# Score products on 64 rows into two banks, queries as two masked copies, and another order of VectorE's work in a stage

## The diff under test

The 64 rows of a half of the partitions (two head pairs of four) are contracted alone: product u reads partitions 64u to 64u+63 of queries and keys and writes bank u, for two sequences at a time. The queries are therefore stored as two full-width copies, with the odd or the even head pairs multiplied by zero, all by ScalarE; `qexp`, its memset and VectorE's share of the query copies are gone. A bank now holds one half of the heads of two sequences, so that the mask is added with other access patterns and the attention-value products wait for the transposes of both banks. TensorE's list issues the scores of two sequences at a time at three places behind the start, and VectorE's list is put in a regular order.

```diff
-        qexp = sb("qexp", [P, KT, BS, PAIRS, S])
+        qsel = sb("qsel", [P, KT, BS, 2, S])
@@ TensorE
-            def scores(n, l, b, s):
-                if s >= 2:
-                    wait(pe, masked, BS * n + s - 1)
-                bank = bank_s[s % 2]
-                for j in range(KT):
-                    for u in range(2):
-                        pp = 2 * j + u
-                        mm = pe.matmul(bank[:, pp * P:(pp + 1) * P].rearrange("p (e k) -> p e k", e=2), qexp[:, j, s, 2 * u:2 * u + 2, :].rearrange("p a q -> p (a q)"),
-                                       kpar[:, j, :, s * S:(s + 1) * S], start=True, stop=True)
-                mm.then_inc(scores_done, 1)
+            def scores(n, l, b, g):
...
+                    wait(pe, masked, BS * n + 2 * g)
+                for s in (2 * g, 2 * g + 1):
+                    for j in range(KT):
+                        for u in range(2):
+                            r, at, last = slice(u * S, (u + 1) * S), (s % 2 * KT + j) * P, s % 2 == 1 and j == KT - 1
+                            mm = pe.matmul(bank_s[u][:, at:at + P].rearrange("p (e k) -> p e k", e=2), qsel[r, j, s, :, :].rearrange("p a q -> p (a q)"),
+                                           kpar[r, j, :, s * S:(s + 1) * S], start=True, stop=True)
+                            if last:
+                                mm.then_inc(scores_done, 1)
@@ pv
-                wait(pe, probsT_ready, BS * n + s + 1)
+                wait(pe, probsT_ready, BS * n + s // 2 * 2 + 2)
@@ TensorE's list
                 for g in range(1, BS // 2):
-                    if g == 1 or (st.mlp and g == 3):
-                        scores(n, l, b, 2 * g)
-                    if st.mlp and g == 1:
-                        up(m, lm, 4)
-                    if g == 1 or st.mlp:
-                        scores(n, l, b, 2 * g + 1)
+                    if g == 1:
+                        scores(n, l, b, 1)
+                        if st.mlp:
+                            up(m, lm, 4)
...
-                    if g == 1 or (g == 2 and not st.mlp):
-                        scores(n, l, b, 2 * g + 2)
+                    if g < 3:
+                        scores(n, l, b, g + 1)
...
@@ VectorE: queries() is gone; the list
-                for g in range(1, BS // 2):
-                    if g == 1 or (st.mlp and g == 3):
-                        shift(n, l, b, 2 * g)
-                    if g == 1 or st.mlp:
-                        shift(n, l, b, 2 * g + 1)
-                    divide(n, 2 * g - 2)
-                    divide(n, 2 * g - 1)
-                    if g == 1 or (g == 2 and not st.mlp):
-                        shift(n, l, b, 2 * g + 2)
-                    if g < 3 and not st.mlp:
-                        finish_tiles(g - 1)
-                        shift(n, l, b, 2 * g + 3)
-                    if g == 2 and st.nxt and not st.late:
-                        stats_a(*st.nxt)
-                    if g == 3 and st.nxt and not st.late:
-                        normalise_a(*st.nxt, m if st.mlp else -1, (0,))
-                    if g == 3 or st.mlp:
-                        finish_tiles(g - 1)
+                for g in range(1, BS // 2 + 1):
+                    if g < BS // 2:
+                        shift(n, l, b, 2 * g)
+                        shift(n, l, b, 2 * g + 1)
+                    elif st.nxt and not st.late:
+                        modulate_a(*st.nxt, m)
+                    divide(n, 2 * g - 2)
+                    divide(n, 2 * g - 1)
+                    if st.mlp and g > 1:
+                        finish_mlp_tile(g - 2)
+                    rest_attnT(n, 2 * g - 2)
+                    rest_attnT(n, 2 * g - 1)
+                    meanwhile(g)
+                    add_projection(n, l, b, g - 1)
+                    if not both_l0:
+                        tile_stats_m(n, l, b, g - 1)
+                    afterwards(g)
@@ meanwhile(g): g 2: statistics of the next input, tiles 0 to 2; g 3: normalise tiles 0 to 2;
@@               g 4: xm_lo of the next stage, variances_m of tiles 0 to 2
@@ afterwards(g): g 2: statistics of tile 3, both variances; g 3: normalise tile 3, pad_mask;
@@                g 4: variances_m of tile 3, the last MLP tile
@@ ScalarE, queries
-                for pr in (0, 1, 2):
-                    r = slice(32 * pr, 32 * pr + 32)
-                    bias = 0.0 if l == 0 else cols[r, COLS["bq"][0] + j:COLS["bq"][0] + j + 1]
-                    act.activation(qexp[r, j, :, pr, :], q_bank[j][r, :].rearrange("p (s q) -> p s q", q=S), ACT.Identity, bias=bias).then_inc(q_act, 1)
+                for x, name in enumerate(("pair0", "pair1")):
+                    bias = 0.0 if l == 0 else bq_par[:, 2 * j + x:2 * j + x + 1]
+                    act.activation(qsel[:, j, :, x, :], q_bank[j][:, :].rearrange("p (s q) -> p s q", q=S), ACT.Identity, bias=bias, scale=col(name)).then_inc(q_act, 1)
```

More of the change, by code:

```diff
@@ L128, in build @@
         bk_par = sb("bk_par", [P, 2])
+        bq_par = sb("bq_par", [P, 2 * KT])
         half_neg = sb("half_neg", [P, NT])
@@ L221, in build @@
         qk_done, v_done = sem("qk_done"), sem("v_done")
-        q_act, q_dve, k_act, k_dve = sem("q_by_act"), sem("q_by_dve"), sem("k_by_act"), sem("k_by_dve")
+        q_act, k_act, k_dve = sem("q_by_act"), sem("k_by_act"), sem("k_by_dve")
         v_act, v_dve = sem("v_by_act"), sem("v_by_dve")
@@ L400, in qkv @@
                     if t == 2:
-                        wait(pe, q_act, 6 * n + 3)
-                        wait(pe, q_dve, 2 * n + 1)
+                        wait(pe, q_act, 4 * n + 2)
                     if t == 3:
@@ L405, in qkv @@
                     split_products(v_at[t], lambda k, w, x: xm[x][:, k, t * P:(t + 1) * P], lambda k, w, x: wqkv[l][w][:, k, 2 * D:3 * D]).then_inc(v_done, 1)
-            def scores(n, l, b, s):
-                if s == 0:
-                    wait(pe, q_act, 6 * n + 6)
-                    wait(pe, q_dve, 2 * n + 2)
+            def scores(n, l, b, g):
+                if g == 0:
+                    wait(pe, q_act, 4 * n + 4)
                     wait(pe, k_act, 2 * n + 2)
                     wait(pe, k_dve, 2 * n + 2)
-                if s >= 2:
-                    wait(pe, masked, BS * n + s - 1)
-                bank = bank_s[s % 2]
-                for j in range(KT):
-                    for u in range(2):
-                        pp = 2 * j + u
-                        mm = pe.matmul(bank[:, pp * P:(pp + 1) * P].rearrange("p (e k) -> p e k", e=2), qexp[:, j, s, 2 * u:2 * u + 2, :].rearrange("p a q -> p (a q)"),
-                                       kpar[:, j, :, s * S:(s + 1) * S], start=True, stop=True)
-                mm.then_inc(scores_done, 1)
@@ L424, in probs_transposes @@
[L424 to L428, removed]
-                else:
-                    wait(pe, probsT_ready, BS * n + s - 1)
-                for pp in range(PP):
-                    mm = pe.transpose(bank_t[s % 2][:, pp * P:(pp + 1) * P], probs[:, s % 4, pp * P:(pp + 1) * P], ident[:, :])
+                else:
+                    wait(pe, masked, BS * n + 2 * g)
@@ L433, in probs_transposes @@
+            def probs_transposes(n, x):
+                wait(pe, probs_ready, BS * n + x + 1)
+                if x < 2:
+                    wait(pe, v_act, 8 * n + 6 + 2 * x)
+                    wait(pe, v_dve, 8 * n + 6 + 2 * x)
+                else:
+                    wait(pe, probsT_ready, BS * n + x - 1)
+                for i in range(4):
+                    mm = pe.transpose(bank_t[x % 2][:, i * P:(i + 1) * P], probs[:, x % 4, i * P:(i + 1) * P], ident[:, :])
                 mm.then_inc(probsT_done, 1)
@@ L447, in pv @@
                     for a in range(2):
-                        mm = pe.matmul(bank_o[s % 2][a * S:(a + 1) * S, pp * VW:(pp + 1) * VW], probsT[:, s % 2, pp * P + a * S:pp * P + (a + 1) * S], vals[:, s, pp, a, :], start=True, stop=True)
+                        mm = pe.matmul(bank_o[s % 2][a * S:(a + 1) * S, pp * VW:(pp + 1) * VW], probsT[:, pp % 2, (s % 2 * KT + pp // 2) * P + a * S:(s % 2 * KT + pp // 2) * P + (a + 1) * S], vals[:, s, pp, a, :], start=True, stop=True)
                 mm.then_inc(pv_done, 1)
@@ L534, in step @@
                         mods_m0_and_gates()
-                        pe.wait_ge(zeroed, 4)
+                        pe.wait_ge(zeroed, 3)
                 if st.mlp:
@@ L544, in step @@
                     return
-                for s in (0, 1):
-                    scores(n, l, b, s)
+                scores(n, l, b, 0)
                 if isinstance(n, int) and n == 0:
@@ L582, in step @@
                         down(m, lm, bm, 2, 6, MC)
-                    if g < 3 and not st.mlp:
-                        scores(n, l, b, 2 * g + 3)
                     project(n, l, g - 1)
@@ L737, in pad_mask, with shift @@
                 dve.tensor_scalar(pad_bf[:, :], pad_u8[:, :], MASKED, None, ALU.mult).then_inc(pad_ready, 1)
[L739 to L743, removed]
```

(81 more changed lines are left out.)

2 lines of the change are left out of this document (removed), and 1 row of the table COLS.

## What the kernel has to compute

```python
def attention(x, wq, wk, wv, masked):          # both layers, scale = 16 ** -0.5
    q, k, v = split_heads(x @ wq + bq, x @ wk + bk, x @ wv + bv)
    scores = where(masked, -inf, einsum("bhqd,bhkd->bhqk", q, k) * scale)
    return einsum("bhqk,bhkd->bhqd", softmax(scores), v)

def block(x, cond):
    x = x + gate_a(cond) * (attention(modulate(layernorm(x), cond)) @ wproj + bproj)
    return x + gate_m(cond) * (gelu(modulate(layernorm(x), cond) @ w1 + b1) @ w2 + b2)
```

## The kernel as it stood

| | before |
|---|---|
| median of three runs | 1003.28 us (1003.26 to 1003.47) |
| the profiled execution: own time, span | 1006.29 us, 1004.5 us |
| TensorE busy (matmul) | 932.0 us, 93% |
| VectorE busy | 792.5 us, 79% |
| ScalarE busy | 507.3 us, 51% |
| GpSimd busy | 225.7 us, 22% |
| score products (L420), 1024 matmul records | 131.6 us, 276 ns each |
| chain that ended last | PE 56%, DVE 25%, issue 12%, ACT 5% |
| mean granted TensorE clock | 0.978 |

### One profiled run, no edit

The page is one execution under the profiler, slowest core; times in us unless marked ns, Lnnn a source line. Parts: engine busy times, 40 slices in busy tenths (PEclk is TensorE's granted clock), DMA queues, the critical chain, the costliest instruction groups (busy, mean ns, idle before and its releaser), DMA issues.

```text
span 1004.5 us, 18804 instructions
## 1 busy us (share of the span) xinstructions
PE 932.0 (93%) x6992; PEld 789.8 (79%) x6992; DVE 792.5 (79%) x1898; ACT 507.3 (51%) x925; POOL 225.7 (22%) x277
## 2 busy tenths in 40 slices
PE   6848969999999999999999999999999999988978
PEld 5847858888878787878878887888878888776867
DVE  5889677796978879797887979798897969777650
ACT  3436427355563736456463645547373555615531
POOL 4337022040401204040220404031040403002010
PEclk9979989999999999999999999999999999997979
DMA  8511010010200002010110102010020000000000
GB/s 294 145 43 43 1 43 1 2 24 1 64 1 10 15 2 64 1 25 1 42 23 2 25 1 64 1 25 2 1 64 1 25 1 25 1 2 1 1 22 22
DMA packets 24410, 28.37 MB, mean 28 GB/s; under 512 B 1856, under 2 KB 22080, under 8 KB 24320
## 3 DMA queue, kind: packets, MB, share of 16 engines
q1 hardware_dynamic: 24320, 27.18, 9.6%
HBM read 22.85 MB, written 4.33 MB: 27 GB/s over the span
## 4 chain that ended last, share of the span: by engine, by line
PE 56%; DVE 25%; issue 12%; ACT 5%; POOL 1%; DMA 1%; DVEq 0%; SPq 0%; POOLq 0%; ACTq 0%
PE bank_l L485 16%; PE bank_l L370 15%; PE bank_o L370 5%; PE bank_s L420 4%; DVE row_max L749 3%; DVE probs L747 3%; PE bank_o L448 3%; PE bank_t L370 3%; DVE xn L638 3%; PE bank_t L432 3%; PE bank_s L370 2%; DVE tmp_mod L655 2%; DVE xm_lo L669 2%; DVE tmp_mod L649 2%; ACT L1034 2%
## 5 line engine op out<-in xcount | busy, mean ns | idle before, releaser
L485 PE MATMUL bank_l<-w,hid 128*128 128x256 f32 x960 | 234.5, 384 | 0.0
L485 PEld LDWEIGHTS bank_l<-w,hid 128*128 128x128 f32 x960 | 172.3, 191 | 19.6
L1013 ACT ACTIVATE probsT<-bank_t 128x512 f32<-128x512 f32 x128 | 69.6, 595 | 135.8 <-PE bank_t L432 135.8
L420 PE MATMUL bank_s<-kpar,qexp 128*128 128x128 f32 x1024 | 131.6, 276 | 0.0
L420 PEld LDWEIGHTS bank_s<-kpar,qexp 128*128 128x128 f32 x1024 | 124.5, 191 | 3.7 <-issue 0.4
L1034 ACT ACTIVATE hid<-bank_l,cols 128x512 f32<-128x512 f32 x128 | 86.5, 687 | 79.6 <-PE bank_l L370 79.2
L370 PE MATMUL bank_l<-xm_hi,w_hi 128*128 128x512 f32 x256 | 110.2, 430 | 11.9 <-ACT hid L1034 7.6
L1122 POOL TENSOR_TENSOR rstd_a<-ve_a,half_neg 128x3 f32<-128x3 f32 (+1 forms) x32 | 22.1, 705 | 421.7 <-DVE ve_a L632 421.7
L370 PE MATMUL bank_l<-xm_hi,w_lo 128*128 128x512 f32 x256 | 102.2, 399 | 0.0
L1008 ACT ACTIVATE probs<-probs 128x512 f32<-128x512 f32 x128 | 77.4, 627 | 42.3 <-DVE probs L751 40.1
L370 PE MATMUL bank_l<-xm_lo,w_hi 128*128 128x512 f32 x256 | 82.8, 405 | 11.8 <-DVE xm_lo L669 11.6
(11 more groups left out here) (146 smaller groups left out, 1859.3 us busy)
## 6 DMA issues: line engine op xcount, KB each, us to landing
gate_a<-gate_table SPq DMA_DIRECT2D x16, 256.0 KB, 5.7
gate_m<-gate_table SPq DMA_DIRECT2D x16, 256.0 KB, 4.3
x_in<-in_x SPq DMA_DIRECT2D x7, 512.0 KB, 5.5
out<-x_attn SPq DMA_DIRECT2D x7, 512.0 KB, 3.3
w<-in_w SPq DMA_DIRECT2D x2, 1024.0 KB, 10.8
hid<-in_w SPq DMA_DIRECT2D x3, 512.0 KB, 3.5
hid<-in_wada SPq DMA_DIRECT2D x1, 1024.0 KB, 7.4
hid<-in_wqkv SPq DMA_DIRECT2D x2, 384.0 KB, 5.8
```

The source lines that it names most:

```text
L420: mm = pe.matmul(bank[:, pp * P:(pp + 1) * P].rearrange("p (e k) -> p e k", e=2), qexp[:, j, s, 2 * u:2 * u + 2, :].rearrange("p a q -> p ...
L485: mm = pe.matmul(bank[:, 0:D], hid[:, c, t * P:(t + 1) * P], w2[l][:, c, :], start=(c == 0), stop=(c == MC - 1))
L1013: act.activation(probsT[:, s % 2, :], bank_t[s % 2][:, :], ACT.Copy).then_inc(probsT_ready, 1)
```

## On the chip

The kernel now needs 1.9% more time.

The change made the kernel slower: a median of 1022.29 us against 1003.38 us, ratio 1.0194 with a 95% interval of 1.0169 to 1.0220. The forecast was 1001 us in a range of 982 to 1018 us.

What follows compares the result with a forecast made beforehand. TensorE seemed the limit (93% busy), but VectorE holds it at fixed points of a stage. A gain of 0.85 us a stage against losses of 0.5 or 1.0 us gave about minus 2 us: 1001 us, range 982 to 1018.

Steps and rivals of the forecast that it cites:

- Pairs on different rows might run side by side: Score products on TensorE: if a pair's halves overlap, a stage's four blocks shrink from about 7 to about 3.5 us; doubted.
- The shorter products do not move the end: TensorE: the first two score blocks stand ahead of waits others end (xm_lo, a GELU); the fourth only replaces one.
- A gain of 0.85 us a stage as VectorE loses its query copies: VectorE: its two query copies (0.76 us for one) vanish, and keys can start some 0.85 us earlier.
- A loss of 0.5 us a stage with layer-1 and 1.0 us with layer-0 attention: VectorE behind add_projection 1: statistics and variances delay the second shifts 0.45 to 0.75 us; normalising the last tile adds more.
- The sum: Gain against loss over the stages: minus 0.35 us in eight, plus 0.15 us in seven, about minus 2 us.
- The way to the other side: Score pairs run one after the other, the moved block costs 0.9 us a stage, end near 1015 us; slower: chance 0.38.

Runs made afterwards that it cites:

- the 980.3 us kernel: The changed kernel with all statistics and variances ahead of add_projection 1, and GpSimd's residual additions held back until four masks are added: 980.3 us, ratio 0.9771 to before.

## Afterwards

### Why the prediction was wrong

The forecast was minus 2 us and the outcome plus 19 us. The main cause of the outcome is TensorE's clock. The change makes TensorE's work shorter and part of VectorE's way longer, so TensorE waits at two places of a stage, for xm_lo and for attn_n, and behind many of these waits the granted clock falls to half: behind 13 of 22 in the eleven stages in the middle, with 0.60 and 0.62 on average over the 4 and 4.5 us that follow. Unread products put into these waits brought the clock from 0.952 back to 0.978 and the time from 1022.3 to 1007.5 us, 14.8 of the 18.9 us lost. A second, smaller cause is the price of VectorE's new order in the stages with layer-0 attention: 1.4 us each, where the forecast had 0.15.

Point by point:

- **Pairs on different rows might run side by side: right.** A block of sixteen score records went from 1.92 to 1.10 us. With neighbours on the same rows a block takes 1.71 instead of 1.16 us. The forecast's sizes were a little off: four blocks of 1.92 us are 7.7 us a stage, not 7, and became 4.4 us. The Trainium skill, "TensorE: Matmul & The Clock Gate", section "Part 3: Packing small matmuls — row/col tiling", says that products on different groups of rows run at the same time; the trace agrees.
- **The shorter products do not move the end: right, and short of the truth.** I held time saved ahead of a wait to be worth nothing. Here it was worth less than nothing: with VectorE's list left in its old order and the new products alone, the kernel took 1020.1 us at clock 0.943, and 1000.9 us once the waits were filled.
- **A gain of 0.85 us a stage as VectorE loses its query copies: right in the middle of a stage, not at its end.** In a layer-1 stage the products with xm_lo begin 13.41 us behind its start instead of 14.12 us, and the later up product that waits for a GELU 26.38 instead of 27.14 us, 0.71 and 0.76 us earlier. But with VectorE's old order and the waits filled, whole stages took 57.4 and 57.6 us instead of 57.5 and 58.2 us: 0.1 us less with layer 0 and 0.6 us less with layer 1.
- **A loss of 0.5 us a stage with layer-1 and 1.0 us with layer-0 attention, late in it, 11 us in all: right in kind, too small with layer 0.** VectorE's new order alone, with the old products and copies, cost 14.0 us, at an unchanged clock: 0.7 us a layer-1 stage and 1.5 us a layer-0 stage. In the changed kernel the shift behind add_projection 1 starts 0.30 us later in a layer-1 and 0.75 us later in a layer-0 stage; 0.45 to 0.75 us was the estimate. Moving one tile's statistics and the variances back ahead of add_projection 1 took 21.3 us off the changed kernel.
- **The sum: here two terms failed.** It set gain against loss at minus 0.35 us in a layer-1 stage and plus 0.15 us in a layer-0 stage, at a constant clock. Where the clock does not fall, the changed products and order give minus 0.4 us (57.8 instead of 58.2 us, with the waits filled) and plus 1.4 us (58.9 instead of 57.5 us, with and without filled waits). The layer-0 term was thus about 1.25 us too small, close to 9 us in seven stages. The other term was left out altogether, and it is the larger: the time lost to the lower clock. Each fall made a stage 1.1 to 1.8 us longer, and in the eleven middle stages, which together took 24.6 us more than before, all but 6.5 us went away when the waits were filled: 18 us for 13 falls. TensorE waited 36.6 us for attn_n instead of 7.9 us, and a wait with a fall behind it cost more than its own length.
- **The way to the other side, that pairs run one after the other and the end lies at 1015 us:** the number was near, the mechanism was not. With products on the same rows put behind one another the kernel took only 5.8 us more than the changed one.

Of the 13 falls, nine stand behind the waits for attn_n and four behind those for xm_lo; the two places were not filled apart. Why one wait of a given length is followed by a fall and the next is not, the runs do not show.

### What to carry to other kernels

When a change shortens the busiest engine's work ahead of a wait, price the wait that it makes on TensorE with the clock: look at the records behind the longest waits for doubled durations, count them, and compare stages with and without them. The span times the granted clock shows quickly that there is something to look for, but it is a bound and not the price. Put shortened work and its consumer's schedule together: against the kernel before, the new products cost 17 us when they were dropped into the old order. With the shifts in VectorE's own idle time and GpSimd's residual additions held back until the layer norm was done, the kernel took 954.7 us, against 985.8 us for the kernel before with GpSimd's additions held back and nothing else changed. So products and order together were then worth 31 us, and the rest of the way down from 1003 us is GpSimd's. An operation that takes two lengths at two places, 830 and 406 ns here, can be the sign of another engine beside it; moving that engine's work away is the test.

### What the runs showed of the hardware

- Two float32 products on different halves of the rows, into different banks, overlap: 1.10 instead of 1.92 us for sixteen records that each last 285 ns instead of 276. Ordered so that neighbours share rows, a block takes 1.71 instead of 1.16 us from its start to the end of its last record.
- The granted clock fell to its lower level behind waits of TensorE of 1.89 us and 2.35 us in a stage and rose again in the same stage, but not each time: 2.35 us at 615.01 us was followed by none. From 200 to 850 us it stayed at full where these waits were filled with products whose result nobody reads. A fall made its stage 1.1 to 1.8 us longer.
- VectorE's normalising of one tile, from SBUF to SBUF, takes 830 ns beside GpSimd's additions and 406 ns without. Its subtraction for xm_lo took up to 1227 ns beside them and at most 693 ns with them held back. Maximum and subtraction of a shift, at 0.69 us each, took the same beside the held-back additions (502.68 and 503.40 us in the 980.3 us kernel) as elsewhere.
